# A bf16 copy of W_o in DRAM, stored by SyncE in the first W_o stage and loaded in the second

### What is the reference?

```python
# per core: x is [2048, 2048] fp32 (8 batch elements, one a core)
def _L0_attn_ref(x, W_dkv, W_dq, W_kr, W_qc, W_qr, W_uk, W_uv, W_o):
    c_kv = x @ W_dkv
    x_dq = x @ W_dq
    k_rope = _apply_rope(x @ W_kr, cos, sin)
    q_nope = jnp.einsum('bsk,hkc->bhsc', x_dq, W_qc)
    q_rope = _apply_rope(jnp.einsum('bsk,hkr->bhsr', x_dq, W_qr), cos, sin)
    k_nope = jnp.einsum('bsk,hkc->bhsc', c_kv, W_uk)
    v = jnp.einsum('bsk,hkd->bhsd', c_kv, W_uv)
    score = (jnp.einsum('bhsc,bhtc->bhst', q_nope, k_nope)
             + jnp.einsum('bhsr,btr->bhst', q_rope, k_rope))
    score = jnp.where(causal, score, -jnp.inf)
    attn = jax.nn.softmax(score / math.sqrt(d_h), axis=-1)
    out = jnp.einsum('bhst,bhtd->bhsd', attn, v)
    out = out.transpose(0, 2, 1, 3).reshape(Bx, Sx, H * d_h)   # 16 heads x 128
    return out @ W_o                                           # W_o: [2048, 2048] fp32

def _L0_ffn_ref(x, wq_gate, s_gate, wq_up, s_up, wq_down, s_down):
    gate = jax.nn.silu(_qlinear(x, wq_gate, s_gate))    # _qlinear: (wq - 128) * scale, int32 wq
    up = _qlinear(x, wq_up, s_up)                       # hidden size 5632
    return _qlinear(gate * up, wq_down, s_down)

x = _layernorm(x + _L0_attn_ref(x, ...), axis=-1)
x = _layernorm(x + _L0_ffn_ref(x, ...), axis=-1)
```

### Which lines change?

SyncE stores each of the 16 `wob` blocks into a DRAM tensor `wo_d` in the first W_o stage, two a token tile, in the layout of the pieces. GpSimd's queue loads the pieces of the second stage from `wo_d`, bf16 and contiguous. ScalarE, VectorE and GpSimd wait for the end of the stores before the first work that overwrites `wob` or reads `wo_d`.

```diff
+    wo_d = nc.dram_tensor("wo_d", [4, W_PIECES, 128, 2048], BF16,
+                          kind="Internal")
...
+        dWs = sem("dWs")
...
# sync_program
+            def wo_store(k):
+
+                q.wait_ge(*wo_landed(k))
+                q.dma_start(
+                    bass.AP(wo_d, (k // 4) * 128 * 2048 + (k % 4) * 512,
+                            [[2048, 128], [W_PIECES * 128 * 2048, 4], [1, 512]]),
+                    wob[k][:, :]).then_inc(dWs, 16)
+
             for t in range(8):
+                for k in (2 * t, 2 * t + 1):
+                    wo_store(k)
                 q.wait_ge(vN, t + 1)
                 q.dma_start(y1_d[t * 128:(t + 1) * 128, :], xn[t % 3][:, :]
                             ).then_inc(dY1[t % 3], 16)
...
# pool_program, piece_load
                 if q == 0:
-                    g.dma_start(buf[:, :],
-                                bass.AP(wo_in, 4 * p * 128 * E + e * 512,
-                                        [[E, 128], [128 * E, 4], [1, 512]])
-                                ).then_inc(s, 16)
+                    if n == 0:
+                        g.wait_ge(dWs, 256)
+                    g.dma_start(buf[:, :], wo_d[e, p, :, :]).then_inc(s, 16)
...
# scalar_program, ahead of the second half's attention
             s.wait_ge(dSc, 32)
+            s.wait_ge(dWs, 256)
...
# vector_program, after_unit
+                    if u == 2:
+                        v.wait_ge(dWs, 256)
```

### Where does the old version spend its time?

How to read it: one execution, slowest core, us unless ns; L and a number is a source line. 1 busy time by engine, 2 the same in 40 slices (tenths; PEclk the granted TensorE clock), 3 DMA queues, 4 the chain that set the end, 5 groups by cost and what they waited for, 6 DMA issues and landing times.

```text
span 2564.7 us, 35892 instructions; the slowest of 8 cores (2510.3 to 2564.7 us)
## 1 busy us (share of the span) xinstructions
PE 2371.1 (92%) x11072; PEld 1074.5 (42%) x11072; DVE 1524.5 (59%) x2640; ACT 745.8 (29%) x1449; POOL 411.8 (16%) x635
## 2 busy tenths in 40 slices
PE   4867799899889999899999999899999999999998
PEld 1334443344334444344444444434444444444443
DVE  2467555788778883547775222368877777613344
ACT  3467512565555661004442000011221221200000
POOL 5765500000000000101111100001111111110000
PEclk9888899999999999899999999999999999999999
DMA  9989894999998988968999588949986665687666
GB/s 158 156 184 154 138 247 123 134 169 151 151 149 154 165 153 150 193 147 130 187 173 206 94 169 157 129 58 147 159 166 97 88 90 85 84 161 160 140 153 200
DMA packets 464938, 378.92 MB, mean 148 GB/s; under 512 B 334064, under 2 KB 362736, under 8 KB 462448
## 3 DMA queue, kind: packets, MB, share of 16 engines
q0 software_dynamic: 77424, 168.39, 44.9%
q1 hardware_dynamic: 387328, 208.24, 37.1%
HBM read 399.68 MB, written 65.01 MB: 181 GB/s over the span
## 4 chain that ended last, share of the span: by engine, by line
PE 70%; DMA 13%; DVE 5%; issue 5%; SPq 3%; ACT 2%; POOL 2%; DVEq 0%; ACTq 0%; POOLq 0%
PE SC L1178 7%; PE SA L1178 7%; PE SD L1178 5%; PE SA L1233 5%; PE SB L1178 5%; PE SD L1233 5%; PE SC L1233 5%; PE SB L1233 5%; PE SD L1117 5%; DMA PTo<-PGo 3%; DMA PTo<-P 3%; PE SC L1117 3%; SPq L593 3%; PE SC L1035 2%; DMA dw<-wd 2%
## 5 line engine op out<-in xcount | busy, mean ns | idle before, releaser
L1557 DVE TENSOR_REDUCE nmx<-SA 128x1 f32<-128x1024 f32 (+1 forms) x176 | 181.9, 1037 | 39.1 <-PE SA L1007 31.2
L1351 ACT ACTIVATE P<-SA,nmx 128x1024 bf16<-128x1024 f32 x128 | 142.7, 1114 | 156.2 <-DVE nmx L1557 153.6
L1557 DVE TENSOR_REDUCE nmx<-SB 128x1 f32<-128x384 f32 (+7 forms) x176 | 132.5, 758 | 47.1 <-PE SB L1013 46.0
L1626 DVE TENSOR_SCALAR dw<-dw 128x2048 bf16<-128x2048 bf16 x40 | 27.7, 693 | 211.1 <-DMA dw<-wd 211.1
L1515 ACT COPY zt<-SA 128x512 f32<-128x512 f32 x8 | 4.7, 586 | 478.7 <-PE SA L1233 474.3
L1117 PE MATMUL SD<-yT,gw 128*128 128x512 f16 x512 | 136.7, 394 | 1.4 <-DMA yT<-y1b 1.4
L1117 PE MATMUL SD<-yT,uw 128*128 128x512 f16 x512 | 131.0, 381 | 0.0
L914 POOL DMA_DIRECT2D a_0a<-wg x128 | 68.0, 533 | 385.7 <-PE SA L1178 221.5
L1178 PE MATMUL SA<-ys_m,a_0a 128*128 128x512 f16 x512 | 121.5, 380 | 2.1 <-ACT zt L1400 2.1
L1178 PE MATMUL SA<-yT,a_0a 128*128 128x512 f16 x512 | 121.8, 381 | 0.3 <-DVE zt L1686 0.3
L1178 PE MATMUL SC<-yT,a_1a 128*128 128x512 f16 x512 | 120.9, 379 | 0.3 <-DVE zt L1686 0.3
(11 more groups left out here) (281 smaller groups left out, 4701.9 us busy)
## 6 DMA issues: line engine op xcount, KB each, us to landing
a_0a<-wg POOLq DMA_DIRECT2D x128, 256.0 KB, 5.2
a_1a<-wu POOLq DMA_DIRECT2D x128, 256.0 KB, 6.8
dwf<-wd POOLq DMA_DIRECT2D x43, 512.0 KB, 7.5
dw<-wd POOLq DMA_DIRECT2D x40, 512.0 KB, 9.5
z_d<-zy SPq DMA_DIRECT2D x72, 256.0 KB, 5.8
rl<-z_d SPq DMA_DIRECT2D x72, 256.0 KB, 8.3
zy<-y_d SPq DMA_DIRECT2D x64, 256.0 KB, 8.7
gw<-wg POOLq DMA_DIRECT2D x24, 512.0 KB, 6.9
```

Of the source, the lines that this page charges most:

```text
L1351: s.activation(probs(h, i)[:, k0:k1], score_bank(st)[:, 0:k1 - k0], AF.Exp, bias=nmx[:, g % 4, c, i % 4:i % 4 + 1], accum_out=lsum[:, g % ...
L1557: v.tensor_reduce(nmx[:, g % 4, c, i % 4:i % 4 + 1], score_bank(st)[:, 0:k1 - k0], AX.X, ALU.max, negate=True).then_inc(vM, 1)
L1626: v.tensor_scalar(buf[:, :], buf[:, :], -128.0, None, ALU.add).then_inc(vWd, 1)
```

### How long did it take before?

| | us |
|---|---|
| time, median of 3 runs | 2590.97 (2577.24 to 2599.85) |
| the profiled execution, slowest core (core 7) | 2564.7 |
| its other cores | 2510.3 to 2554.6 |
| TensorE busy, core 7 | 2371.1 (92%) |
| VectorE, ScalarE, GpSimd busy | 1524.5, 745.8, 411.8 |
| first W_o stage, core 7 | 307.6 to 423.6 |
| second W_o stage, core 7 | 1014.6 to 1139.2 |
| store of a 1 MB y1 tile, load of a 1 MB x tile, issue to landing | 4.6, 6.7 |
| W_o piece, issue to landing: min, median, max | 5.5, 10.3, 34.9 |
| TensorE's wait for a W_o piece in the second stage: cores 0, 2, 3, 4, 5, 6 | 7.6, 7.1, 11.4, 6.9, 14.1, 5.7 |
| TensorE's wait for a transpose `PTo<-P` ahead of that stage, core 7 | 5.0 |

### What was expected?

The prediction took TensorE, busy 92% of the span, to bound the kernel. Gains of 9 us in sum, less 1 us for a late last transpose, gave 8 us off, or 2583 us, in a range of 2564 to 2599.

### Faster or slower?

New time over old: 0.995, so faster.

The change takes 2559.12 us (median of 24 runs), the kernel before 2576.99 us (24 runs). The ratio is 0.995, with a 95% interval of 0.9927 to 0.9974: 13 us faster, between 7 and 19. The medians are of all runs; ratios, intervals and mean spans leave out those in which cores ran at a lower granted clock or that took over 1.5% longer than the fastest. Since the slowest of eight cores sets each time and varies from run to run, I also use the mean span of the eight cores, averaged over the runs of a kernel; for the change it is 2529.5 us.

The account below looks back on a forecast made before the run.

Parts of the forecast that it names:

- a credit of 9 us: Sum of forecast gains: shorter wait and less clock loss in the second W_o stage, fewer waits for transposes at about 990 us.
- a debit of 1: First W_o stage: 1 us taken off the gain for a late last transpose.
- The wait in the second stage falls by 7 us: Second W_o stage: TensorE's 11.77 us stop for the third quarter's blocks falls by about 7 us with bf16 blocks.
- the clock loss by 1: Second W_o stage: sixteen products after the stop take 5.53 us instead of 3.62; about 1 us of that goes.
- 1 to 2 us from the transposes ahead of the stage: At about 990 us TensorE waits 5.0 us for transposes competing with the first two W_o blocks; 1 to 2 us gained.
- SyncE's backlog: First W_o stage: 1 MB stores take 4.6 us each, some 3 us a tile backlog, falling back in the last three.
- The waits for the stores' end: Waits for the end of the added stores lie behind work that ends later anyway, so no cost was taken.
- 1 us for a late transpose: First W_o stage: TensorE should hardly notice the backlog; 1 us taken off for a late last transpose.

### Why was the prediction right, and where it was wrong?

The main cause of the 13 us is the loads of the second W_o stage. With the pieces loaded as contiguous bf16 and no stores at all (from another tensor of the same type and size, so that W_o was left out of that stage) the kernel took 0.9891 of the time of before (0.9837 to 0.9945), and with the stores put in alone 1.0024 (0.9983 to 1.0065). In that stage the DMA engines are full (a share of 1.01), and the piece of W_o that the third quarter needs landed up to 34.9 us after its issue on core 7. After the change it landed after 24.0 us, and TensorE's wait fell from 11.77 to 0.95 us there, and from 9.2 to 2.2 us in the mean of the cores. Against this stands a loss at the end of the first W_o stage: the stores leave TensorE idle for 14.6 us in the 20 us behind it, and before it was 6.1.

- **The time.** I predicted 8 us less, and the ratio of 0.995 is 13 us less (7 to 19). The direction holds and the size is near. The median of 24 runs, 2559.12 us, lies just under my range of 2564 to 2599 us; the kernel before, which the range was reckoned from at 2591, has a median of 2577 us in as many runs. That the sum came near is in part luck: it had a credit of 9 us and a debit of 1, and the traces show a credit of 11 us (7.1 in the stage and 3.9 ahead of it), a debit of nearly 10 (8.5 at the seam and 1.1 in the first stage), and some 9 us returned in the mixed stage, of which I had nothing.
- **The wait in the second stage falls by 7 us, the clock loss by 1.** The wait fell by 7.0 us, and the stage with its clock loss by 7.1, in a second trace of the change by 8.0. My reckoning was by bytes alone: 6 MB of reads ahead of and with the late piece become 5 MB, so 40 us become 33. Bytes are only part of it. With the same bf16 bytes loaded in runs of 1 KB the wait fell to 5.1 us and the stage by 3.2 us; the rows of 4 KB brought the rest. The other way to be wrong was that the wait were a matter of place behind the eight gate and up loads: with the late piece issued ahead of them, still fp32, the wait moved to the next pieces and stayed 10.0 us.
- **1 to 2 us from the transposes ahead of the stage.** Undersized: TensorE's idle time in the last part of the mixed stage fell from 7.8 to 3.9 us in one trace of the change and 5.2 in the other, 2.6 to 3.9 us.
- **SyncE's backlog is some 3 us a tile while x is loaded, and falls back in the last three tiles.** This is the step that failed. The cost of a store was near: I took 4.6 us per MB, the time from issue to landing of a y1 tile, and the packets of the stores took 4.3, or about 5.5 with what they added to the packets of x, y1 and the transposes (44 us for 8 MB, mean of the cores). But it was never summed up over the stage. At a DMA share of 0.78 in 116 us the stage had about 26 us of DMA time to spare, and eight stores at 4.6 us ask for 37, so by the forecast's own cost about 11 us of work was left at the end. Five tiles at 3 us make 15 us, and three tiles at a share of 0.62 + 4.6/14 = 0.95 give back 2 us. (The 0.62 was read as the share after x; an x tile still falls in that window, issued at 392.40 us. At the 0.48 behind it three tiles would give back 8 us.) Measured, the share was 1.10 at 400 to 424 us and 1.08 in the 20 us behind the stage, and transposes kept SyncE for 7 to 12 us each instead of 3 to 5. With the copy stored in rows of 4 KB the added DMA time was about 24 us, which fits in the 26: the share behind the stage was 0.30, and TensorE's idle time there 5.8 us, no more than before.
- **The waits for the stores' end lie behind work that ends later; 1 us for a late transpose.** Wrong by the same backlog. SyncE issued the last two stores at 428.02 us, ScalarE waited 9.2 us for them before its first exponential, and TensorE's idle time behind the first W_o stage went from 6.1 to 14.6 us. I had checked that TensorE does not stop inside the stage, which was true, and not what waits at its end. A wait like this is paid in full: 8.36 us of idle copies at that place, with no stores, made the kernel before 1.0059 of its time (1.0016 to 1.0102).

On SyncE's queue the traces show transposes and stores getting in each other's way in program order. The Trainium skill ("DMA: Bandwidth & Descriptors", section "Queues, rings and completion order") says that SyncE's DMAs use one ring on each of the 16 engines and are consumed in ring order. The trace fits that and does not show the order inside the rings: a transpose issued behind two stores and a y1 tile keeps SyncE for 12.29 us, and it was 3.05 us without the stores.

What stays open: the parts do not add up inside the mixed stage. From the first product of the first W_o stage to the last of the second, the mean of the cores is 812.0 us before, 802.0 with the change and 800.9 in its second trace, so the 10 to 11 us that these traces show fit the 7 to 19 us of the runs. But the terms that I can name are +1.1 us in the first stage, +8.5 at the seam, -3.9 ahead of the second stage and -7.1 in it, about -1 us. The other 9 us are in the rest of the mixed stage. Against the kernel before, this rest is 8.6 and 8.8 us shorter in the two traces of the change, 5.7 with the stores alone and 3.2 with the copy in rows of 4 KB. In the three traces without stores it goes from 1.8 us shorter to 5.4 longer. So something in the mixed stage seems to return part of the debit when there are stores. These are single traces, with means uncertain by some 4 us, and no run isolated it.

### What carries over to other kernels?

Before adding transfers to a stage, sum up its DMA time: the share of the whole stage times its length, plus what is added, against that length. Here that sum alone (26 us to spare, 37 asked for) told of the backlog. Cost a store by the length of its runs and not only by its bytes: here 8 MB in 1 KB runs took 34 us of DMA time and in 4 KB rows about 21 us, and the second fitted. When a queue gets more to do, follow it to the last thing that some engine waits for, also if the engine that sets the time never stops inside the stage. Where the DMA engines are full, ask whether moving one load ahead only moves the wait, as it did here; fewer bytes in longer rows took it away.

### What did the runs show of the hardware?

- Row length counted on both sides. The same 8 MB stored in 1 KB runs left TensorE idle for 14.6 us in the 20 us behind the first W_o stage, and in 4 KB rows for 5.8 us; loading them in 4 KB rows made the second stage 114.7 us, and in 1 KB runs 118.6 us, against 121.8 us for fp32 in 2 KB runs. By these single traces, of the 7.1 us about 3 come with halved bytes though the runs are shorter, and 4 from the long rows.
- The packets of the stores took 66 ns each at 1 KB and about 164 ns at 4 KB, 4.3 and 2.6 us of the 16 engines per MB (mean of the cores). Beside the 1 KB stores the transposes' packets of 256 B took 32 ns instead of 25; beside the 4 KB stores they stayed at 25.
- A DMA transpose keeps the queue that issues it longer when the queue is loaded: on core 7, 2.6 to 5.3 us before, up to 12.29 us with the stores.
- A stop can cost TensorE its clock on top: behind the 11.77 us wait the next sixteen products took 5.53 us instead of 3.62, at a mean granted clock of 0.64, and behind one of 0.95 us they took 3.61 us at 1.00.
